# Two attention and expert layers: normalisation and division on GpSimd, the expert mix eleven steps behind its first matmul, scores between exponents, no matmuls with zero weights

### What does this kernel compute?

```python
# x: (4, 1024, 128) f32; 16 heads of 8; 8 experts of 128x128, top 2, plus a shared one
x = x + attn_a(layernorm(x))   # softmax over all keys, the causal mask set to zero after it
x = x + ffn(layernorm(x))      # silu(x@w1[e]) * (x@w3[e]) @ w2[e], weighted by the router's gates
x = x + attn_b(layernorm(x))   # rotated q and k, softmax over all keys, then w_out and bias
x = x + ffn(layernorm(x))

def layernorm(x):
    return (x - mean(x)) / sqrt(var(x) + 1e-5)
def attn(q, k, v):
    return softmax(q @ k.T / sqrt(8)) @ v
```

### Which lines change?

The application of the layer normalisation moves from VectorE to GpSimd, which also makes the negated mean; the copy of the mean into a buffer of its own goes. The multiplication of the attention sums by their reciprocals moves from VectorE to GpSimd, as an item of its own two steps behind the sums; the reciprocal stays on VectorE. In an expert unit h3 stands one step behind h1 (three before), Pool's product two (four before), the mix eleven (seven before) and the gate thirteen (nine before). Scores are placed between the two exponent matmuls of a step, with a LEAD of 26 steps (30 before). ScalarE's copy of a span's sums stands after the last weighting. The matmuls with zero weights in the first batch (fill) are left out; those of the first steps (warm) stay. The order numbers of releases are counted apart from those of results.

```diff
-FILL_AT = 3
-LEAD = 30
+LEAD = 26
 TURN_AT = 2
-X_SLOTS = 3
+X_SLOTS, HIDDEN_AFTER = 3, 1
+H3_AT, Y_AT, GATE_AT = 1, 11, 13
 PACE, LATE_PACE, LATE_FROM = 7, 5, 800
...
-    return staged(at, (0, ("stats", 0, c)), (1, ("moments", 0, c)), (4, ("apply", 0, c)), (6, ("turn", 0, c)),
+    return staged(at, (0, ("stats", 0, c)), (1, ("moments", 0, c)), (3, ("apply", 0, c)), (6, ("turn", 0, c)),
...
-    return staged(at, (0, ("stats", 2, c)), (1, ("moments", 2, c)), (5, ("apply", 2, c)), (8, ("turn", 2, c)),
+    return staged(at, (0, ("stats", 2, c)), (1, ("moments", 2, c)), (3, ("apply", 2, c)), (8, ("turn", 2, c)),
...
-    return staged(at, (0, ("stats", layer, c)), (1, ("moments", layer, c)), (5, ("apply", layer, c)),
+    return staged(at, (0, ("stats", layer, c)), (1, ("moments", layer, c)), (3, ("apply", layer, c)),
...
-    return staged(at, (0, ("h1", k)), (3, ("h3", k)), (4, ("hidden", k)), (7, ("y", k)), (9, ("gate", k)))
+    return staged(at, (0, ("h1", k)), (H3_AT, ("h3", k)), (H3_AT, ("product", k)), (H3_AT + HIDDEN_AFTER, ("hidden", k)),
+                  (Y_AT, ("y", k)), (GATE_AT, ("gate", k)))
...
-        more, at = routed(1, b * HALVES, HALVES, (b + 1) * HALVES * of_chunk + 11)
+        more, at = routed(1, b * HALVES, HALVES, (b + 1) * HALVES * of_chunk + 13)
...
-        at = (CHUNKS + c + 1) * of_chunk + 9
+        at = (CHUNKS + c + 1) * of_chunk + 12
...
-            if free + 9 >= TOTAL:
+            if free + GATE_AT >= TOTAL:
                 break
...
-        add_side(side, {(p + 1) * UNITS + 2 * WEIGH_LAG + 3: [("sums", p)]})
+        add_side(side, staged((p + 1) * UNITS + 2 * WEIGH_LAG + 3, (0, ("sums", p)), (2, ("finish", p))))
...
+        both = scores_of(step + LEAD) if step + LEAD < TOTAL else []
         for k in range(2):
             items.append(("exp", blk, part * 2 + k))
-            whole = blk + 1 - WEIGH_LAG
-            if part and not k and whole > 0 and whole % NT == 0:
-                items.append(("copy", whole // NT - 1))
-        if step + LEAD < TOTAL:
-            items += scores_of(step + LEAD)
+            items += both[k:k + 1]
+        items += both[2:]
         if part and diagonal(blk):
             items.append(("mask", blk))
         if blk >= WEIGH_LAG:
             items.append(("weigh", blk - WEIGH_LAG, part))
-            if part and blk < NG * HALVES * NT and blk % NT == FILL_AT:
-                items.append(("fill", blk - WEIGH_LAG))
+            if part and (blk + 1 - WEIGH_LAG) % NT == 0:
+                items.append(("copy", (blk + 1 - WEIGH_LAG) // NT - 1))
...
-        pool.wait_ge(s.stats_kept, i + 1)
+        pool.wait_ge(s.stats_done, (i + 1) * CT)
         if i >= 2:
             pool.wait_ge(s.rstd_done, i - 1)
         pool.tensor_scalar(m.shifted[:, i % 2, :], m.mv[:, i % 2, :, 1], EPS, 0.0, ALU.add, ALU.add
                            ).then_inc(s.shifted, 1)
-        pool.wait_ge(s.shifted, i + 1)
+        pool.tensor_scalar(m.lower[:, i % 2, :], m.mv[:, i % 2, :, 0], -1.0, 0.0, ALU.mult, ALU.add
+                           ).then_inc(s.shifted, 1)
+        pool.wait_ge(s.shifted, 2 * (i + 1))
         pool.tensor_tensor(m.rstd[:, c * CT:(c + 1) * CT], m.shifted[:, i % 2, :], m.expo[:, :], ALU.pow
                            ).then_inc(s.rstd_done, 1)
 
+    def apply(layer, c):
+        n, i = counts.nth("apply", layer, c), counts.nth("stats", layer, c)
+        pool.wait_ge(s.rstd_done, i + 1)
+        if n >= 2:
+            turned = [item for item in counts.turns if item[0] == "turn"][n - 2]
+            pool.wait_ge(s.filled[SCALAR], counts.use(*turned) + 1)
+        for t in range(CT):
+            tile = c * CT + t
+            last = pool.tensor_scalar(m.xn[:, n % 2, t * P:(t + 1) * P], m.x[:, tile_cols(tile)],
+                                      m.lower[:, i % 2, t:t + 1], m.rstd[:, tile:tile + 1], ALU.add, ALU.mult)
+        last.then_inc(s.xn_done, 1)
+
...
-    def add_heads(p):
-
+    def finish(p):
         n, half = place(p)
         _, b, g = group_of(n)
-        cols = m.x[:, chunk_cols(b * HALVES + half)].rearrange("p (t d) -> p t d", t=CT)[:, :, g * GR:(g + 1) * GR]
-        heads = m.heads[:, p % 2 * CT:(p % 2 + 1) * CT, :, :]
-        pool.wait_ge(s.finished, p + 1)
-        pool.tensor_tensor(cols, cols, heads.rearrange("p t h d -> p t (h d)"), ALU.add).then_inc(s.headed, 1)
+        c, turn = b * HALVES + half, slice(p % 2 * CT, (p % 2 + 1) * CT)
+        src = m.sums[:, p % 2 * CHUNK:(p % 2 + 1) * CHUNK].rearrange("p (t h r) -> p t h r", t=CT, h=GH)
+        if masked_after(n):
+            dst = m.heads[:, turn, :, :]
+        else:
+            if c >= 2:
+                pool.wait_ge(s.filled[SCALAR], counts.use("oturn", c - 2) + 1)
+            dst = m.attn[:, c % 2, :].rearrange("p (t n h d) -> p t n h d", t=CT, n=NG, h=GH)[:, :, g, :, :]
+        pool.wait_ge(s.inverted, p + 1)
+        pool.tensor_tensor(dst, src[:, :, :, 0:HD], m.recip[:, turn, :, :].to_broadcast([P, CT, GH, HD]), ALU.mult
+                           ).then_inc(s.finished, 1)
+        if masked_after(n):
+            cols = m.x[:, chunk_cols(c)].rearrange("p (t d) -> p t d", t=CT)[:, :, g * GR:(g + 1) * GR]
+            pool.wait_ge(s.finished, p + 1)
+            pool.tensor_tensor(cols, cols, dst.rearrange("p t h d -> p t (h d)"), ALU.add).then_inc(s.headed, 1)
 
...
-        dve.wait_ge(s.stats_done, (i + 1) * CT)
-        applied = [item for item in counts.kind["apply"] if item[2] == c and item[1] < layer]
-        if applied:
-            dve.wait_ge(s.xn_done, counts.nth(*applied[-1]) + 1)
-        dve.tensor_copy(m.mean[:, c * CT:(c + 1) * CT], m.mv[:, i % 2, :, 0]).then_inc(s.stats_kept, 1)
 
...
-    def apply(layer, c):
-        i = counts.nth("apply", layer, c)
-        dve.wait_ge(s.rstd_done, counts.nth("stats", layer, c) + 1)
-        if i >= 2:
-            turned = [item for item in counts.turns if item[0] == "turn"][i - 2]
-            dve.wait_ge(s.filled[SCALAR], counts.use(*turned) + 1)
-        for t in range(CT):
-            tile = c * CT + t
-            last = dve.tensor_scalar(m.xn[:, i % 2, t * P:(t + 1) * P], m.x[:, tile_cols(tile)],
-                                     m.mean[:, tile:tile + 1], m.rstd[:, tile:tile + 1], ALU.subtract, ALU.mult)
-        last.then_inc(s.xn_done, 1)
-
-    def finish(p):
-        n, half = place(p)
-        _, b, g = group_of(n)
+    def invert(p):
         turn = slice(p % 2 * CT, (p % 2 + 1) * CT)
-        dve.wait_ge(s.freed[SCALAR], counts.use("sums", p) + 1)
+        dve.wait_ge(s.freed[SCALAR], counts.freed("sums", p) + 1)
+        if p >= 2:
+            dve.wait_ge(s.finished, p - 1)
         src = m.sums[:, p % 2 * CHUNK:(p % 2 + 1) * CHUNK].rearrange("p (t h r) -> p t h r", t=CT, h=GH)
         dve.reciprocal(m.recip[:, turn, :, :], src[:, :, :, HD:HD + 1]).then_inc(s.inverted, 1)
-        dve.wait_ge(s.inverted, p + 1)
-        if masked_after(n):
-            if p >= 2:
-                dve.wait_ge(s.headed, p - 1)
-            dst = m.heads[:, turn, :, :]
-        else:
-            c = b * HALVES + half
-            if c >= 2:
-                dve.wait_ge(s.filled[SCALAR], counts.use("oturn", c - 2) + 1)
-            dst = m.attn[:, c % 2, :].rearrange("p (t n h d) -> p t n h d", t=CT, n=NG, h=GH)[:, :, g, :, :]
-        dve.tensor_tensor(dst, src[:, :, :, 0:HD], m.recip[:, turn, :, :].to_broadcast([P, CT, GH, HD]), ALU.mult
-                          ).then_inc(s.finished, 1)
 
...
-    def fill():
-
-        for t in range(CT):
-            pe.matmul(m.acc[:, t * P:(t + 1) * P], m.zeros[:, :], m.ident[:, :], start=False, stop=False,
-                      skip_group_check=True)
-
```

More of the change, by code:

```diff
@@ L266, in ended @@
     items = [("weigh", blk, part) for blk in range(last - WEIGH_LAG, last) for part in range(2)]
-    items += [("copy", p), ("sums", p)]
+    items += [("copy", p), ("sums", p), ("finish", p)]
     units = list(range(done, 2 * LAYER_UNITS))
@@ L275, in ended @@
         add_side(side, {1 + i * (late - 1) // len(stages): stage})
-    items += [("h1", done), ("h3", done)]
+    items += [("h1", done), ("h3", done), ("product", done)]
     for i, k in enumerate(units):
@@ L279, in ended @@
         if i + 1 < len(units):
-            items += [("h1", k + 1), ("h3", k + 1)]
+            items += [("h1", k + 1), ("h3", k + 1), ("product", k + 1)]
         items.append(("mix", k))
@@ L322, in __init__ @@
                 chained += 1
+        self.read = {SCALAR: {}, VECTOR: {}}
+        for item in plan:
+            held = ("h3", *item[1:]) if item[0] == "product" else item
+            if held[0] in READER and item[0] != "h3":
+                read = self.read[READER[held[0]]]
+                read[held] = len(read)
         added = [("y" if item[0] == "gate" else "omix", *item[1:]) for item in plan if item[0] in ("gate", "oadd")]
@@ L332, in use, with freed @@
         return self.uses[READER[item[0]]][item]
+    def freed(self, *item):
```

(63 more changed lines are left out.)

4 lines of the change are left out of this document (2 added, 2 removed).

### What did one profiled run look like?

One profiled execution on the slowest core, in us unless ns is written; L12 is line 12 of the kernel. 1 busy time (PEld: TensorE's weight loads), 2 busy tenths in 40 slices (PEclk: granted clock), 3 DMA queues, 4 the chain that ended last, 5 costly groups with the idle time before them and its releaser, 6 DMA issues.

```text
span 1904.1 us, 44343 instructions
## 1 busy us (share of the span) xinstructions
PE 1852.5 (97%) x16816; PEld 885.6 (47%) x16816; DVE 1566.8 (82%) x3083; ACT 1432.9 (75%) x2840; POOL 883.0 (46%) x1210
## 2 busy tenths in 40 slices
PE   6999999999999999999999999999999999999997
PEld 3444444444444444444444444444444444444446
DVE  4988998888888888988889888988888888788826
ACT  3388887777777777777788787778877877777782
POOL 6142333455655567555643434435334454544520
PEclk8599998999999999999999999999999999999999
DMA  7111110000100101001100101001100010000000
GB/s 254 35 68 68 58 42 3 1 28 27 52 2 35 35 24 47 2 35 35 35 35 2 51 25 62 2 2 52 40 19 8 2 30 29 24 2 8 7 2 12
DMA packets 39380, 61.91 MB, mean 33 GB/s; under 512 B 5632, under 2 KB 20608, under 8 KB 39040
## 3 DMA queue, kind: packets, MB, share of 16 engines
q1 hardware_dynamic: 39168, 59.08, 9.5%
HBM read 30.74 MB, written 27.26 MB: 30 GB/s over the span
## 4 chain that ended last, share of the span: by engine, by line
PE 86%; DVE 9%; ACT 2%; issue 2%; POOL 1%; DMA 0%; DVEq 0%; ACTq 0%; POOLq 0%
PE ps_sum L1212 28%; PE ps_banks L1178 20%; PE ps_banks L1232 11%; PE ps_banks L1153 9%; PE ps_banks L1253 8%; DVE negmax L940 5%; PE ps_banks L1124 2%; PE ps_banks L1167 2%; PE ps_banks L1131 1%; DVE xn L958 1%; PE ps_banks L1110 1%; PE ps_banks L1223 1%; ACT sums L810 1%; PE ps_banks L1138 1%; PE ps_banks L1160 1%
## 5 line engine op out<-in xcount | busy, mean ns | idle before, releaser
L940 DVE TENSOR_REDUCE negmax<-ps_banks 128x1 f32<-128x512 f32 x2048 | 1280.7, 680 | 196.0 <-PE ps_banks L1153 192.4
L803 ACT ACTIVATE probs<-ps_banks 128x512 f32<-128x512 f32 x2048 | 1085.7, 604 | 195.2 <-PE ps_banks L1178 182.5
L1153 PE MATMUL ps_banks<-kx,qx 24*128 24x512 f32 x2048 | 650.0, 507 | 7.4 <-DVE hid L991 3.6
L1178 PE MATMUL ps_banks<-qx,kx 26*128 26x512 f32 x2048 | 528.6, 500 | 3.5 <-DVE hid L991 1.8
L1212 PE MATMUL ps_sum<-probs,vg 128*9 128x256 f32 (+1 forms) x6144 | 463.8, 374 | 6.8 <-ACT sums L810 6.0
L1178 PEld LDWEIGHTS ps_banks<-qx,kx 26*128 26x128 f32 x2048 | 197.3, 183 | 374.1 <-issue 168.1
L692 POOL TENSOR_SCALAR scaled<-scaled,gates 128x128 f32<-128x128 f32 x516 | 182.9, 372 | 283.1 <-ACT scaled L854 244.2
L1153 PEld LDWEIGHTS ps_banks<-kx,qx 24*128 24x128 f32 x2048 | 260.4, 185 | 103.6 <-ACT probs L803 55.1
L664 POOL TENSOR_TENSOR pdiag<-probs,causal 128x512 f32<-128x512 f32 x128 | 163.5, 1278 | 173.3 <-ACT probs L803 172.4
L680 POOL TENSOR_TENSOR hid<-hid,first 128x512 f32<-128x512 f32 x129 | 164.9, 1278 | 125.8 <-DVE hid L991 121.4
L1212 PE MATMUL ps_sum<-probs,w 128*9 128x256 f32 (+1 forms) x2560 | 187.7, 365 | 2.0 <-ACT sums L810 1.3
(11 more groups left out here) (104 smaller groups left out, 1289.0 us busy)
## 6 DMA issues: line engine op xcount, KB each, us to landing
qk_rows<-limbs SPq DMA_DIRECT2D x36, 512.0 KB, 3.5
qx<-qk_rows SPq DMA_DIRECT2D x128, 96.0 KB
kx<-qk_rows SPq DMA_DIRECT2D x128, 96.0 KB
qx<-mlimbs SPq DMA_DIRECT2D x512, 2.0 KB
qk_rows<-prod_c SPq DMA_DIRECT2D x8, 512.0 KB, 3.7
qk_rows<-prod_s SPq DMA_DIRECT2D x4, 512.0 KB, 2.7
out_dram<-x SPq DMA_DIRECT2D x8, 256.0 KB, 2.3
x<-in_x SPq DMA_DIRECT2D x3, 512.0 KB, 5.9
```

The source lines that it names most:

```text
L803: act.activation(m.probs[:, blk % PROB_SLOTS, EXP_HEADS[k], :], bank, ACT.Exp, scale=SCALE).then_inc(s.freed[SCALAR], 1)
L940: dve.tensor_reduce(m.negmax[:, unit // UNITS % 2, half, col:col + 1], bank, AX.X, ALU.max, negate=True).then_inc(s.freed[VECTOR], 1)
L1153: pe.matmul(bank_of(("scores", unit, k)), m.qx[rows, n % SLOTS, tile * P:(tile + 1) * P], m.kx[rows, n % SLOTS, half * CHUNK:(half + 1) * ...
L1178: pe.matmul(bank, m.kx[rows, n % SLOTS, j * P:(j + 1) * P], m.qx[rows, n % SLOTS, half * CHUNK:(half + 1) * CHUNK], start=True, stop=True) ...
```

### How fast was the old version?

| what | before |
|---|---|
| median of three runs | 1905.57 us |
| profiled execution, its own time | 1906.13 us |
| its span | 1904.1 us |
| TensorE (PE) busy | 1852.5 us, 97% |
| TensorE weight loads (PEld) busy | 885.6 us, 47% |
| VectorE (DVE) busy | 1566.8 us, 82% |
| ScalarE (ACT) busy | 1432.9 us, 75% |
| GpSimd (POOL) busy | 883.0 us, 46% |
| row maxima (L940, DVE) | 2048 of 680 ns, 1280.7 us |
| exponentials (L803, ACT) | 2048 of 604 ns, 1085.7 us |
| gate scaling (L692, POOL) | 516 of 372 ns, 182.9 us |

### What was predicted before the run?

The prediction took the matrix engine, coupled through seven PSUM banks to VectorE, as the bound in most stages. 1905.6 - 24 - 8 - 5 - 3 + 4 = about 1870 us, 8 times in 10 between 1838 and 1900 us.

### Did it help?

The kernel now needs 4.3% less time.

The kernel after takes 1822.7 us (median of four runs, 1818.91 to 1832.35) against 1905.95 us for the kernel before in the same session: 83 us less, a ratio of 0.9565 with a 95% interval of 0.9527 to 0.9602. The profiled execution took 1822.73 us, its span is 1821.0 us. Its mean granted clock was 0.978, against 0.976 in the profiled execution before, so taken as a whole the gain does not come from a higher clock.

A forecast was written before the change was run, and what follows sets the result against it.

The forecast's parts named there:

- of the 25.7 us for the product I count 8 us: Weight loads waiting for VectorE's expert product: the later mix and scores between the exponent matmuls were to save 8 us.
- The bound: In most stages the matrix engine, coupled through seven PSUM banks to VectorE, sets the end; its waits there total 139.1 us.
- The work taken off VectorE: Normalisation and division of the heads moved to Pool, 72.8 us; a third, 24 us, was counted as saved.
- The shorter lead, 5 us: Prologue: LEAD of 26 shortens it by four steps of two maxima of 680 ns, saving 5 us.
- the left-out matmuls, 3 us: Matmuls with zero weights, 9.3 us, standing where VectorE is full as well; leaving them out was to save 3 us.
- A falling clock: Without the zero-weight matmuls, 1.2 GHz for some forty more microseconds: near 1930 us; slower by over 1% had chance 0.08.
- The tail, 4 us against it: End of the kernel: one or two expert units move there, and Pool answers later; 4 us lost together.

### Why the prediction missed: the expert steps were sized by the wrong wait

The kernel went from 1906 to 1823 us, 83 us faster; 1870 us with a range of 1838 to 1900 was forecast. The direction was right and the size was not.

**Main cause.** The expert steps are the largest part that acts alone: put into the kernel before by themselves, they gave 1864.3 against 1911.3 us, 47 us. Taken out of the kernel after, they cost 67 us. These steps are the lags within an expert unit: h3 one step behind h1 where it was three, and the mix eleven where it was seven. The second part is the division on Pool: with it back on VectorE at its old place, the kernel after took 1887.1 us, 62 us more by the ratios. Its share is less certain, for the mean clock was 0.958 in these runs against 0.976, and by an estimate from runs of the same kernel at different clocks (12 to 21 us for 0.01) 22 to 38 of the 62 us go with that; in the profiled run some 20 us fell behind the last scores, where the clock stood at 1.2 GHz for 40 us.

**The step that failed: "of the 25.7 us for the product I count 8 us".** The prediction sized the lag of the mix, together with the order of the scores, by the weight loads' wait for VectorE's product, and put the move of h3 at nothing, without a word on it. With the expert steps alone in the kernel before, that wait fell from 25.7 to 18.1 us, close to the 8 us counted, and yet the kernel gained 47 us. What fell beside it were the waits of the two engines that read the banks: ScalarE's for the exponent matmuls from 182.5 to 131.5 us (112.4 us in the kernel after), and VectorE's for the scores from 192.4 to 127.1 us. Two more runs show that h3's place drives ScalarE's wait: in the kernel after, h3 alone put back to three steps behind h1 cost 26 us and raised the wait to 159.9 us; the mix alone put back to seven cost 9 us and left it at 119.2 us. The reading that fits, from one place in each of two timelines and so argued rather than shown, is that h3's matmuls leave ScalarE without work, so they are cheap while ScalarE still has its two passes of 0.60 us over h1 (it then stood 0.46 us), and cost it 1.03 us of standing still otherwise. Why both lags together cost 67 us and singly 26 and 9 us stays open; one candidate is the mix's wait for Pool's product, 19.6 us with both put back, and 0.4 and 4.3 us with one. The order of the scores, counted with it, is worth about 9 us, within the uncertainty.

**The bound.** It was said that the matrix engine coupled through the banks to VectorE sets the end, by 139.1 us of waits for VectorE's instructions. The coupling is there, but these waits rose to 162.6 us in the faster kernel. They were no measure of what could be won. ScalarE's wait for the exponent matmuls followed the time better, though not in proportion; VectorE's wait for the scores did not (192.4 us before, 197.9 us after).

**The work taken off VectorE**, 72.8 us, counted at a third, 24 us. For the division this may have been too little: it alone cost 62 us to undo, though it was 28.6 us of those 72.8 us, and with 22 to 38 us of that put down to the clock, 24 to 40 us are left, about the whole of those 28.6 us and not a third. VectorE also stood at each span's reciprocal for ScalarE's copy of the sums, 50 us in 48 places, which the prediction did not read. With the reciprocal alone put back there the kernel after lost 7 to 14 us, no more than its interval leaves open, though 30 us of that wait came back. Nor was it enough to move the division two steps later on VectorE: in the kernel before that gave 1917.3 against 1907.5 us, and most of these 10 us may be the lower clock (0.971 against 0.975). The 47 us that the reciprocal waited less came back as 38.5 us more waiting for scores and 10 us more of busy time, of which the multiplications are only 2.9 us.

**Parts are not additive.** Expert steps and division undone singly cost 67 and 62 us of a gain of 83. And the kernel after with only its division put back (0.9889) is slower than the kernel before with only the expert steps (0.9744), although it has the normalisation on Pool, the shorter lead and the order of the scores besides. Much of that may be its lower clock (0.958 against 0.976). Whether the normalisation on Pool brings anything by itself was not tried.

**The shorter lead, 5 us, and the left-out matmuls, 3 us.** No gain is seen there. The first exponential starts at 71.9 us against 71.0 us (69.7 to 73.1 us over all kernels, with either lead), and the matrix engine waits 23.1 us for the normalised tiles, now Pool's, against 16.9 us for VectorE's. The first hundred steps take 158.6 us against 154.6 us, with the clock from 100 to 150 us at 0.86 where it was 1.00 with the matmuls of zero weights; in all seven kernels without them it is 0.86 to 0.93 there, and in all four with them 1.00. A falling clock had been named as what could bring the kernel to 1930 us. It did fall there, and cost a few us; but from 200 to 350 us it is 1.00 against 0.93 before, so leaving the matmuls out lost nothing clear in clock as a whole. Neither part was run alone, so their share is argued, not shown.

**The tail, 4 us against it.** From step 997 to the end it is 93.6 us against 91.8 us: right in kind, and small.

### What carries over to other kernels?

Where engines work in one fixed order on a short ring of buffers, look up the waits of the engines that read the ring, not only those of the one that fills it; try to put matmuls that give a reader nothing to do right behind those that give it too much. A change of lags can be worth more than the wait for the product that names it: 47 us here, where that wait was 25.7 us. Before an item is moved in the queue of VectorE, see what Pool runs at that moment: the multiplication over two SBUF inputs took 0.41 us on Pool and up to 3.43 us beside it. And compare the clocks of two kernels before their times are put down to waits: here a difference of 0.018 goes with some 22 to 38 us.

### What did the runs show of the hardware?

VectorE's multiplication of two SBUF inputs (128x128) took 0.29 us at its shortest and up to 3.43 us. In the longest case it started while Pool was in an instruction of 2.36 us, and ended only behind the one of 1.27 us that Pool started right after it. The maxima, which read PSUM, kept a mean of 0.68 us in every run. The Trainium skill, SBUF — State Buffer, section "Who interferes with whom", says that a VectorE instruction with two SBUF inputs contends with a GpSimd instruction that reads SBUF, and that the shared port pair is an exclusive lock. The trace agrees, with 3.43 us, and adds that the wait here outlasted one instruction of Pool.

Pool did the same multiplication in 0.41 us against VectorE's 0.29 us undisturbed, and the normalisation of a tile in 0.45 us against a median of 0.34 us. The Trainium skill, GPSIMD Engine Reference, section "Engine selection", has element-wise work with two inputs about twice as slow on GpSimd; here the multiplication took 1.4 times as long, and the measurement decides.

The mean granted clock differed between two kernels of nearly the same work on one chip, in four runs each: 0.974 to 0.977 with the expert steps alone in the kernel before, 0.962 to 0.965 with the late division added. So did it between the kernel after (0.968 to 0.980) and the same with its division back on VectorE (0.948 to 0.968). What makes it fall was not found.
